# Three-pass fp32r query projection with a split Wq, and a casting DMA for the high half of Wo

## What was changed

Units 0 and 2 keep the fp32 query projection (NATIVE_Q). For the other six Wq is split on the chip: ScalarE rounds it to fp32r (wq_hi), VectorE subtracts for the steps k = 0 and 1 and GpSimd for k = 2 and 3 (wq_lo). The normalised input is split once in the same way, and each step of the projection is three fp32r matmuls (hi by hi, hi by lo, lo by hi). ScalarE no longer rounds Wo: a DMA from GpSimd's queue, which casts to fp32r, loads wo_hi from HBM, a second read of Wo. Output projections run two units late in place of three, with three buffers of each half in place of four, and are placed anew in units 5 to 7 and in unit 2. SyncE's loads are issued in another order, and GpSimd's list of operations is reordered. The LoRA matrices share the memory of the third kv weight buffer. New semaphores, the memory alias and the dropped lines on them are left out of the diff.

```diff
@@ -64,8 +64,9 @@
 HEAD_HALVES = (slice(0, GRP // 2), slice(GRP // 2, GRP))
 QBUF = 2
 KVBUF = 3
-LAG = 3
+LAG = 2
 OBUF = LAG + 1
+NATIVE_Q = (0, 2)
 WARM_UP = 13
 
 
...
@@ -98,6 +98,10 @@
         rstd = sb("rstd", [P, HALVES])
 
         wq_raw = [sb(f"wq_raw{i}", [P, KT, QW]) for i in range(QBUF)]
+        wq_hi = sb("wq_hi", [P, KT, QW], F32R)
+        wq_lo = sb("wq_lo", [P, KT, QW], F32R)
+        xT_hi = sb("xT_hi", [P, KT, P], F32R)
+        xT_lo = sb("xT_lo", [P, KT, P], F32R)
         wkv_raw = [sb(f"wkv_raw{i}", [P, KT, 2 * D]) for i in range(KVBUF)]
         wo_raw = [sb(f"wo_raw{i}", [P, GRP, HID]) for i in range(2)]
         wo_hi = [sb(f"wo_hi{i}", [P, GRP, HID], F32R) for i in range(OBUF)]
...
@@ -196,6 +204,10 @@
 
             return 1 if t == OWN else 2
 
+        def splits_before(g):
+
+            return g - sum(n < g for n in NATIVE_Q)
+
         block = ctx.enter_context(nc.Block())
 
         @block.sync
@@ -213,8 +225,11 @@
 
             def load_wq(g):
 
-                if g >= QBUF:
+                if g >= QBUF and g - QBUF in NATIVE_Q:
                     sp.wait_ge(q_made, g - QBUF + 1)
+                elif g >= QBUF:
+                    sp.wait_ge(wq_front_made, splits_before(g - QBUF + 1) * KT // 2)
+                    sp.wait_ge(wq_back_made, splits_before(g - QBUF + 1) * KT // 2)
                 sp.dma_start(wq_raw[g % QBUF][:, :, :], wq[g]).then_inc(wq_in[g % QBUF], 16)
 
             def load_wo(g):
@@ -228,14 +243,15 @@
             load_wkv(1)
             load_wq(1)
             load_wo(0)
+            sp.wait_ge(lora_made, KT)
             load_wkv(2)
-            for g in range(KVH):
+            for g in range(KVH + 1):
+                if g + 2 < KVH:
+                    load_wq(g + 2)
+                if g >= 2:
+                    load_wo(g - 1)
                 if g + KVBUF < KVH:
                     load_wkv(g + KVBUF)
-                if g + 2 < KVH:
-                    load_wq(g + 2)
-                if g + 1 < KVH:
-                    load_wo(g + 1)
             for half in range(2):
                 sp.wait_ge(out_copied, half + 1)
                 cols = slice(half * HID // 2, (half + 1) * HID // 2)
@@ -306,10 +322,27 @@
 
                     pe.wait_ge(q_rotated, u)
                     pe.wait_ge(q_exp, u)
-                pe.wait_ge(wq_in[u % QBUF], 16 * (u // QBUF + 1))
+                if u in NATIVE_Q:
+                    pe.wait_ge(wq_in[u % QBUF], 16 * (u // QBUF + 1))
+                else:
+                    pe.wait_ge(xT_lo_made, 1)
                 for k in parts:
                     first, last = k == 0, k == KT - 1
-                    mm = pe.matmul(q_bank[:, :], xT[:, k, OWN, :], wq_raw[u % QBUF][:, k, :], start=first, stop=last)
+                    if u in NATIVE_Q:
+                        mm = pe.matmul(q_bank[:, :], xT[:, k, OWN, :], wq_raw[u % QBUF][:, k, :],
+                                       start=first, stop=last)
+                        continue
+                    pe.wait_ge(wq_hi_made, splits_before(u) * KT + k + 1)
+                    if k < KT // 2:
+                        pe.wait_ge(wq_front_made, splits_before(u) * KT // 2 + k + 1)
+                    else:
+                        pe.wait_ge(wq_back_made, splits_before(u) * KT // 2 + k - KT // 2 + 1)
+                    hi, lo = wq_hi[:, k, :], wq_lo[:, k, :]
+                    pe.matmul(q_bank[:, :], xT_hi[:, k, :], hi, start=first, stop=False)
+                    pe.matmul(q_bank[:, :], xT_hi[:, k, :], lo, start=False, stop=False)
+                    mm = pe.matmul(q_bank[:, :], xT_lo[:, k, :], hi, start=False, stop=last)
+                if not last:
+                    mm.then_inc(q_front_made, 1)
                 if last:
                     mm.then_inc(q_made, 1)
 
@@ -342,7 +375,7 @@
             def output(u, heads=range(GRP), part=0):
 
                 pe.wait_ge(o_ready, u + 1 + part)
-                pe.wait_ge(wo_hi_made, u * GRP + heads[-1] + 1)
+                pe.wait_ge(wo_hi_in[u % OBUF], 16 * (u // OBUF + 1))
                 pe.wait_ge(wo_lo_made, u * GRP + heads[-1] + 1)
                 for h in heads:
                     pe.matmul(out_bank[:, :], o_r[u % OBUF][:, h, :], wo_hi[u % OBUF][:, h, :],
@@ -380,7 +413,7 @@
                     project_kv(u + 1, (PAST,))
 
                 if last:
-                    output(u - 2, range(0, 2))
+                    output(u - 2, range(GRP - 1, GRP))
                     pe.wait_ge(eff_summed, 3)
                     pe.wait_ge(q_rotated, UNITS)
                     pe.wait_ge(q_exp, UNITS)
@@ -411,13 +444,11 @@
                     project_q(u + 2, range(0, KT // 2))
                 if u + 2 == UNITS:
                     output(u - LAG)
-                    output(u - LAG + 1, range(0, 1))
                 elif not last:
                     if u >= LAG:
                         output(u - LAG, range(0, 1))
                 else:
-                    output(u - 2, range(2, GRP))
-                    output(u - 1, range(0, 1))
+                    output(u - 1, range(0, 2))
 
                 pe.wait_ge(kg_made, u + 1)
                 pe.wait_ge(qg_made, u + 1)
@@ -435,17 +466,17 @@
                 if u + 2 < UNITS:
                     project_q(u + 2, range(KT // 2, KT))
                 if u + 2 == UNITS:
-                    output(u - LAG + 1, range(1, GRP - 1))
+                    output(u - 1, range(0, 1))
                 if not last:
                     turn_kraw(u + 1)
                 else:
-                    output(u - 1, range(1, 2))
+                    output(u - 1, range(2, GRP - 1))
                 pe.wait_ge(k2_copied, u + 1)
                 pe.matmul(state_in, k2[:, :], kv[u % 2][:, PAST, 1, :], start=True, stop=True).then_inc(state_made, 1)
-                if last:
-                    output(u - 1, range(2, GRP - 1))
-                elif LAG <= u and u + 2 < UNITS:
+                if LAG <= u and u + 2 < UNITS:
                     output(u - LAG, range(1, GRP - 1))
+                elif u + 2 == UNITS:
+                    output(u - 1, range(1, 2))
 
                 if u < LAG:
                     project_kv(u + 2, (OWN,))
@@ -456,7 +487,7 @@
                 if LAG <= u and u + 2 < UNITS:
                     output(u - LAG, range(GRP - 1, GRP))
                 elif u + 2 == UNITS:
-                    output(u - LAG + 1, range(GRP - 1, GRP))
+                    output(u - 1, range(2, GRP - 1))
 
                 pe.wait_ge(state_copied, u + 1)
                 parts = [lin_bank[:, n * QW // NB:(n + 1) * QW // NB] for n in range(NB)]
@@ -507,11 +538,15 @@
                                    norm_bank[half][:, 0:HID // 2].rearrange("p (k t) -> p k t", k=KT // 2), ACT.Copy)\
                        .then_inc(xT_made[2], 1)
 
-            def split_wo(g, h):
-                act.wait_ge(wo_in[g % 2], 16 * (g // 2 + 1))
-                if g >= OBUF:
-                    act.wait_ge(out_made, g - OBUF + 1)
-                act.activation(wo_hi[g % OBUF][:, h, :], wo_raw[g % 2][:, h, :], ACT.Copy).then_inc(wo_hi_made, 1)
+            def round_wq(g, parts):
+
+                if g in NATIVE_Q or g >= KVH:
+                    return
+                act.wait_ge(wq_in[g % QBUF], 16 * (g // QBUF + 1))
+                for k in parts:
+                    if g > 1:
+                        act.wait_ge(q_front_made if k < KT // 2 else q_made, g)
+                    act.activation(wq_hi[:, k, :], wq_raw[g % QBUF][:, k, :], ACT.Copy).then_inc(wq_hi_made, 1)
 
             def find_rstd(r, t):
 
@@ -539,6 +574,8 @@
             copy_norm(0, PAST)
             find_rstd(1, OWN)
             copy_norm(1, OWN)
+            act.activation(xT_hi[:, :, :], norm_bank[OWN][:, :].rearrange("p (k t) -> p k t", k=KT), ACT.Copy)\
+               .then_inc(xT_hi_made, 1)
             find_rstd(1, PAST)
             copy_norm(1, PAST)
 
@@ -618,6 +655,7 @@
                                lin_bank[:, :].rearrange("p (n h t) -> p h n t", n=NB, h=GRP)[:, heads, :, :],
                                ACT.Copy, scale=0.5).then_inc(o_copied, 1)
 
+            round_wq(1, range(KT))
             exp_q(0)
             copy_kv(0)
             bend_gates(0)
@@ -638,12 +676,8 @@
                     copy_o(u - 1)
                 if not last:
                     exp_q(u + 1)
-                    split_wo(u, 0)
                 if not last:
                     copy_kv(u + 1)
-                else:
-                    split_wo(u, 0)
-                split_wo(u, 1)
 
                 act.wait_ge(masked, u + 1)
                 for r in range(ROWS):
@@ -652,15 +686,12 @@
                 a.then_inc(e_made, 1)
                 if not last:
                     exp_k(u + 1)
-                else:
-                    split_wo(u, 2)
-                    split_wo(u, 3)
                 act.wait_ge(k2_turned, u + 1)
                 if u >= 1:
                     act.wait_ge(state_made, u)
```

(73 more changed lines are left out.)

## The computation

```python
x = x + 0.5 * ffn(layernorm(x))      # DoRA-like: x @ (W + B A).T, scaled per column
x = x + attn(layernorm(x))
x = x + 0.5 * ffn(layernorm(x))

def attn(h):                         # 32 query heads, 8 kv heads, D = 128, HID = 512
    q, k, v = h @ Wq, h @ Wk, h @ Wv # fp32; g = k
    qs, ks_ = softmax(q), softmax(k) # over D
    gs = log_sigmoid(g) / 16
    o_lin = gla_scan(qs, ks_, v, gs) # S = S * exp(g_t) + k_t v_t^T; o_t = q_t S
    y = sliding_window_attn(rope(q), rope(k), v)   # blocks of 64, own and previous
    o_ = (0.5 * y + 0.5 * o_lin).astype(bfloat16).astype(float32)
    return o_ @ Wo                   # (4096 x 512)
```

## The kernel as it stood

| | |
|---|---|
| median of 3 runs | 156.03 us (155.37 to 178.32) |
| profiled execution, its own time | 156.25 us |
| span of its slowest core (core 7) | 154.5 us (cores 151.8 to 154.5) |
| granted TensorE clock, all cores | 1.0 |
| PE busy | 147.8 us (96%) |
| DVE busy | 101.4 us (66%) |
| ACT busy | 98.0 us (63%) |
| POOL busy | 80.7 us (52%) |
| DMA | 23.96 MB, mean 155 GB/s |

### Its profile

How to read it: one execution, slowest core, us unless ns; L and a number is a source line. 1 busy time by engine, 2 the same in 40 slices (tenths; PEclk the granted TensorE clock), 3 DMA queues, 4 the chain that set the end, 5 groups by cost and what they waited for, 6 DMA issues and landing times.

```text
span 154.5 us, 2594 instructions; the slowest of 8 cores (151.8 to 154.5 us)
## 1 busy us (share of the span) xinstructions
PE 147.8 (96%) x724; PEld 109.1 (71%) x724; DVE 101.4 (66%) x321; ACT 98.0 (63%) x344; POOL 80.7 (52%) x82
## 2 busy tenths in 40 slices
PE   7998898999899999999999999999999999999993
PEld 7842344748668967867886787688778987776881
DVE  2428863547596597969859954993699597257541
ACT  3143522357966997697699669677967798763130
POOL 3002400332764967778578694666666568566100
PEclk9999999999999999999999999999999999999999
DMA  4988999239991299089339609404300610000001
GB/s 99 245 165 233 330 346 360 107 116 232 349 338 59 51 322 310 0 295 252 136 119 325 242 0 354 189 4 136 140 0 0 231 45 0 0 0 2 4 0 68
DMA packets 5102, 23.96 MB, mean 155 GB/s; under 512 B 576, under 2 KB 960, under 8 KB 3040
## 3 DMA queue, kind: packets, MB, share of 16 engines
q1 hardware_dynamic: 4752, 23.33, 46.5%
q10 hardware_dynamic: 336, 0.46, 1.2%
HBM read 23.53 MB, written 0.26 MB: 154 GB/s over the span
## 4 chain that ended last, share of the span: by engine, by line
PE 78%; DMA 13%; DVE 4%; SPq 1%; issue 1%; ACT 1%; DVEq 0%
PE bank L327 16%; PE bank L312 15%; DMA wq_raw<-wq_dram 6%; DMA effT<-fwT_dram 6%; PE bank L429 5%; PE bank L468 5%; PE bank L464 4%; PE bank L348 4%; PE bank L350 4%; PE bank L395 4%; PE bank L454 3%; PE bank L262 3%; PE bank L491 2%; PE bank L377 2%; PE bank L402 2%; PE bank L444 1%
## 5 line engine op out<-in xcount | busy, mean ns | idle before, releaser
L963 POOL TENSOR_TENSOR wo_lo<-wo_raw,wo_hi 128x512 fp32r<-128x512 f32 x32 | 40.4, 1275 | 12.0 <-ACT wo_hi L514 11.8
L312 PE MATMUL bank<-wq_raw,xT 128*128 128x512 f32 x64 | 30.3, 596 | 1.0 <-DMA wq_raw<-wq_dram 0.8
L327 PE MATMUL bank<-wkv_raw,xT 128*128 128x256 f32 x128 | 30.1, 379 | 0.0
L327 PEld LDWEIGHTS bank<-wkv_raw,xT 128*128 128x128 f32 x128 | 23.5, 190 | 3.6 <-issue 1.0
L514 ACT ACTIVATE wo_hi<-wo_raw 128x512 fp32r<-128x512 f32 x32 | 20.3, 639 | 0.0
L941 POOL TENSOR_TENSOR rc_q<-rc_q,rs_q 128x512 f32<-128x512 f32 x8 | 12.9, 1608 | 14.1 <-DVE rs_q L773 14.1
L855 DVE CUSTOM_DVE_ANT_0 sc<-bank,cst 128x128 f32<-128x128 f32 x32 | 7.5, 287 | 17.6 <-PE bank L395 17.6
L312 PEld LDWEIGHTS bank<-wq_raw,xT 128*128 128x128 f32 x64 | 10.9, 190 | 9.9 <-issue 9.2
L348 PE MATMUL bank<-wo_hi,o_r 128*128 128x512 f32 x32 | 15.2, 476 | 0.0
L650 ACT ACTIVATE sc<-sc,scmin 128x128 f32<-128x128 f32 x32 | 12.5, 403 | 1.7 <-DVE scmin L855 1.7
L562 ACT ACTIVATE es_q<-bank,nmax_q 128x128 f32<-128x128 f32 x32 | 11.3, 370 | 3.5 <-DVE rs_q L773 3.5
(11 more groups left out here) (121 smaller groups left out, 322.0 us busy)
## 6 DMA issues: line engine op xcount, KB each, us to landing
wq_raw<-wq_dram SPq DMA_DIRECT2D x8, 1024.0 KB, 9.4
wo_raw<-wo_dram SPq DMA_DIRECT2D x8, 1024.0 KB, 6.7
wkv_raw<-wkv_dram SPq DMA_DIRECT2D x8, 512.0 KB, 7.3
effT<-fwT_dram SPq DMA_DIRECT2D x4, 256.0 KB, 8.3
cst<-consts_dram SPq DMA_DIRECT2D x1, 512.0 KB, 15.5
x<-xs_dram SPq DMA_DIRECT2D x1, 256.0 KB, 4.5
x<-xs_dram ACTq DMA_DIRECT2D x1, 256.0 KB, 7.3
mT<-mag_dram SPq DMA_DIRECT2D x1, 256.0 KB, 10.8
```

The lines of the kernel that those rows point to most:

```text
L312: mm = pe.matmul(q_bank[:, :], xT[:, k, OWN, :], wq_raw[u % QBUF][:, k, :], start=first, stop=last)
L327: mm = pe.matmul(kv_made_in[:, t, :, :], xT[:, k, t, :], wkv_raw[u % KVBUF][:, k, :], start=k == 0, stop=k == KT - 1)
L963: pool.tensor_tensor(wo_lo[g % OBUF][:, h, :], wo_raw[g % 2][:, h, :], wo_hi[g % OBUF][:, h, :].bitcast(F32), ALU.subtract).then_inc(wo_lo ...
```

## A guess before measuring

TensorE was taken to bound the kernel where the change acts. Projection saving, earlier Wq load, moved outputs and new waits summed to 156.0 - 3.9 - 0.4 + 0.9 + 0.8 = 153.4 us, range 151.4 to 156.6.

## On the chip

Change in run time: +26.4%.

The changed kernel takes 196.4 us (median of 4 runs, 196.29 to 196.5), the kernel before 155.8 us beside it: a ratio of 1.264, interval [1.260, 1.267]. The profiled execution took 196.38 us, its slowest core 194.6 us (cores 190.8 to 194.6). It is 26% slower, where 153.4 us was forecast.

What follows compares the result with a forecast made beforehand.

Steps and rivals of the forecast that it cites:

- the price of the fuller engines: Units 1 to 5: added subtractions on VectorE and GpSimd plus an unpriced DMA issue cost 0.8 us of new waits.
- The 0.90 us that the prediction gave VectorE: VectorE's only slack before krT, set against up to 2.2 us of added subtractions a unit.
- The way to the other side: Casting DMA occupies GpSimd or locks it against VectorE's subtractions: period near 15 us, 160 us total; slower by over 2% 0.11.
- The saving on TensorE: Query projection: three fp32r passes replace fp32 steps; a unit's four steps 3.44 to about 2.79 us, six units 3.9 us.
- The 0.4 us forecast for the earlier load of Wq: Unit 2: Wq's load no longer stands behind the kv load, so TensorE's short wait goes, about 0.4 us.
- the 1.2 us more that the prediction's terms give: Unit 2: four moved output heads add 1.9 us; a split projection's four steps go from 3.44 to about 2.79.
- 1 us less than before had been forecast: Units 6 and 7 lose one and three output heads; 0.5 us counted back in each.

## Afterwards

### Why the prediction was wrong

**The main cause.** Once a unit GpSimd issues a DMA and then runs four to six operations without a pause. An operation of VectorE with both inputs in SBUF that is dispatched in the last 0.1 us of the issue or up to 0.2 us behind it gets no turn until that run ends. The victims were an old multiplication of VectorE (effT by colscale, once ahead of the scores of each of units 1 to 4) and the sum in its place in unit 5: 7.34 to 7.35 us where the kernel before had 1.11 to 1.33. In unit 6 the second of two sums took 4.74 us. The operation stands ahead of the copy of krT, so TensorE stood idle 4.6 to 6.6 us ahead of its scores in units 1 to 5. With nothing changed but short waits of GpSimd for its own operations, the multiplication fell to 1.93 us and the kernel from 196.4 to 158.7 us (one run). With ScalarE rounding Wo and no DMA in that place the kernel took 160.6 us; a memset there, of 0.53 us where an issue takes 0.60, left it at 160.2, and a plain DMA there, with no cast, made it 199.4.

**Where the 38 us lie.** From the scores of unit 0 to those of unit 5 the changed kernel needs 144.19 - 41.19 = 103.0 us, the one with the short waits 109.88 - 38.86 = 71.0: 32 of the 37.7 us between their spans (194.6 and 156.9), 6.4 a unit. Of the 32 us, 24.5 are time in which TensorE stood idle. In the other 7.4 it was busy longer with as many matmuls (389), which goes with its clock: after each hole it runs partly at the lower of its two levels, 1.2 GHz. Behind the hole ahead of the scores of unit 1 the granted clock was 0.50 from 62 to 66 us, and 0.98 from 66 to 70. The scores themselves took 2.04 us behind the hole, against 1.05 in a unit of the kernel before. Of the 5.7 us outside these stretches 3.4 lie behind the scores of unit 5, where the sum of unit 6 took its 4.74 us, and 2.3 ahead of those of unit 0, which began anywhere from 38.3 to 40.6 us in kernels without the fault. A stretch from the scores of unit 1 to those of unit 2, of the changed kernel, then two of the one with the waits, from unit 1 to 2 and from unit 4 to 5 (columns: stretch, its length, busy us of PE, PEld, DVE, ACT, POOL, granted clock, DMA share, GB/s):

```profile
61.02:82.51 21.49, 14.88 (x74) 12.81 (x74) 18.17 (x39) 10.98 (x40) 12.07 (x12) 0.82 0.49 173
```

```profile
53.26:67.40 14.14, 12.73 (x73) 10.52 (x74) 12.90 (x39) 10.98 (x41) 13.01 (x13) 1.00 0.98 301
...
95.87:109.88 14.01, 14.01 (x82) 12.11 (x81) 12.81 (x39) 11.12 (x43) 13.04 (x13) 1.00 0.43 156
```

**The step that failed: the price of the fuller engines.** The prediction took 0.8 us of new waits for units 1 to 5 together. From the scores of unit 0 to those of unit 5 the kernel before needed 108.10 - 38.99 = 69.1 us and the changed one 103.0, 33.9 more. The prediction priced a meeting of VectorE and GpSimd from the trace before, at one operation of the other engine (1.12 us, the shortest of four; the others took 1.32 to 1.33), and counted GpSimd's DMA issue, without a price, only as time of GpSimd. The issue by itself is short, 0.60 us. What the trace before could not show is the two together, as it has no DMA on GpSimd's queue. The Trainium skill (SBUF — State Buffer, "SBUF: two separate sides" and "Who interferes with whom") has VectorE instructions with two SBUF inputs contend with GpSimd instructions that read SBUF, whoever starts first holding the shared pair of ports for the whole instruction. The kernel before agrees, with 1.33 us of VectorE's multiplication beside 1.73 us of GpSimd's next operation. The memset, which reads nothing, agrees as well: it took its 0.53 us while VectorE's subtraction was still running. For the changed kernel a wait of one instruction would give at most 1.28 + 0.68 us, and it measured 7.34: the measurement decides.

The slack was also read where it was largest. The 0.90 us that the prediction gave VectorE ahead of the copy of krT are those ahead of the scores of unit 4; ahead of the scores of units 1 to 3 the kernel before copied krT without a wait, and the copy ended only 0.6 us ahead of the scores. A subtraction of 1.33 us in front of it, and a multiplication of 1.93 us in place of 1.33, did not fit in there even without the fault: with the short waits TensorE still stood idle 1.2 us ahead of the scores of units 1 and 2.

**The way to the other side.** The prediction's strongest rival named the casting DMA, as several microseconds of GpSimd's time or as a lock between GpSimd and VectorE, with 160 us. The engines were right, the size was not: each of five units was 6.8 us longer than before and not 1, the cast had no part in it, and the DMA's issue held GpSimd for 0.60 us.

**The saving on TensorE.** This step was nearly right. A pass did take 0.23 us, the first of each half 0.32, so a unit's projection took 2.9 us where 2.8 was forecast. In the kernel with the short waits a unit with outputs took 14.01 us, against 14.55 before: 0.54 of the 0.65 expected.

**Why even without the fault nothing was gained.** The forecast was 153.4 us, and the three kernels that are free of the fault, keep the split and load Wo early enough took 158.7 to 160.6. In the one with the short waits unit 1 took 14.14 us against 13.04 before, with TensorE busy for 12.73, VectorE for 12.90 (10.30 before) and GpSimd for 13.01 (9.58 before): there TensorE waits, and 0.65 saved on it is worth nothing. The kernel with the DMA in its place and all projections in fp32, so that no Wq is split, shows the split as the reason: its stretch from the scores of unit 0 to those of unit 1 took 13.46 us and the next one 13.05, against 14.2 to 14.4 and 14.0 to 14.1 in those three with the split. The 0.4 us forecast for the earlier load of Wq came there (13.46 against 13.89 before) and was lost again with the split. Unit 2 took 14.46 us with the short waits against 13.04 before, with the four heads of output moved into it, near the 1.2 us more that the prediction's terms give. Over the five stretches the kernel with the short waits needs 71.0 us, the one with fp32 projections 70.2, the kernel before 69.1: against fp32 projections the split gave back 0.1 us in unit 2 and 0.55 in each of units 3 and 4, and cost 0.9 and 1.1 in units 0 and 1. Forecast was 0.8 us of new waits over all units; unit 1 alone became 1.1 longer than before. At the end GpSimd makes seven wo_lo in the last unit in place of four and waits 1.17 us for the last DMA, issued at 134.39 and landed 7.1 us later:

```profile
141.56 4.96 POOL L1018 TENSOR_TENSOR wo_lo<-wo_raw,wo_hi 128x512 fp32r<-128x512 f32 x4 [1.17 <-DMA wo_hi<-wo_dram]
```

From the scores of unit 5 to the end that kernel needs 47.0 us, the kernel before 154.5 - 108.10 = 46.4, where 1 us less than before had been forecast, and more for the last projection. What each of these is worth alone at the end was not tried.

### What to carry to other kernels

Before you move a load to GpSimd's queue, look at what VectorE does with two SBUF inputs in the microsecond behind its issue, and how long GpSimd then runs without a wait: that run, not one instruction, can be the price. A wait of GpSimd for its own last operation was a cheap cure (196.4 to 158.7 us here); moving the DMA by one operation only chose another victim (186.5 us). And when one engine bounds with two others at about three quarters of it, read the saving against the next engine's busy time in the same unit with the added work in it, and the slack in the unit where it is smallest.

### What the runs showed of the hardware

- Behind a DMA issued by GpSimd (casting or plain), VectorE's operation with two SBUF inputs waited for a whole unbroken run: 7.34 us behind six operations, 5.88 behind five, about 4.7 behind four. Without the DMA it had its turn at the next boundary, in a run at least as long (1.75 us).
- Requests in the last 0.1 us of the issue and up to 0.2 us behind its end were passed over until the run ended; requests 1.8 and 2.0 us behind it, in an unbroken run, were not. Where between them the border lies, and what in GpSimd makes it, stays open.
- A pause of GpSimd for its own semaphore was enough to give VectorE its turn.
